# Prologue of an audio tower: the embedding's bias loaded apart, the small weights' totals and scaling moved

### What does this kernel compute?

```python
h = ewma_both_ways(x) @ tokW.T + tok_b                     # embedding, 256 wide
h = h + attention(layernorm(h))                            # wq, wk, wv, layernorm, wo: quantised
h = h + down(silu(gate(layernorm(h))) * up(layernorm(h)))  # quantised, 1024 inside

def weight_quant(w):
    scale = 1.0 / jnp.clip(jnp.mean(jnp.abs(w)), 1e-05, None)
    return jnp.clip(jnp.round(w * scale), -1, 1) / scale
```

### What was edited?

The bias of the embedding (256 of 1152 columns of the vectors) gets a load of its own behind the embedding's weight, with a semaphore that both raise; the other vectors are loaded behind the small weights. TensorE and VectorE wait for that semaphore before the first embedding, and total the small weights behind it (step 7). VectorE scales the small weights at the end of iteration -3, behind the quantisation factors of the first sequence. In iteration -2, TensorE and ScalarE wait for the small weights at step 1 instead of ahead of step 0, and VectorE's totals of gate and up, which stood ahead of step 0, stand at step 2 and step 7.

```diff
--- before.py
+++ after.py
@@ -144,6 +144,7 @@
         SMALL, BIG = (WQ, WK, WV, WO), (WG, WU, WD)
         small_loaded = sem("w_small_loaded")
         big_loaded = [sem(f"w_big_loaded{i}") for i in range(2)]
+        tokens_loaded = sem("w_tokens_loaded")
         vectors_loaded = sem("w_vectors_loaded")
         ident_zero = sem("w_ident_zero")
         constants_set = sem("w_constants_set")
@@ -337,10 +338,13 @@
                 if live(it, MAXIMA):
                     load_shift(0, m, 1 - parity)
                 if isinstance(it, int) and it == -EMBED:
-                    sp.dma_start(w.tokw[:, :], tokw_t).then_inc(vectors_loaded, 16)
-                    sp.dma_start(w.vec[:, :], vectors.broadcast_to((P, vectors.shape[1]))).then_inc(vectors_loaded, 16)
+                    first = VEC["tok_b"][1]
+                    sp.dma_start(w.tokw[:, :], tokw_t).then_inc(tokens_loaded, 16)
+                    sp.dma_start(vec("tok_b"), vectors[:, 0:first].broadcast_to((P, first))).then_inc(tokens_loaded, 16)
                     sp.dma_start(qkv_f, qkv_t.rearrange("(h p) n -> p h n", p=128)).then_inc(small_loaded, 16)
                     sp.dma_start(wo_f, wo_t.rearrange("(h p) n -> p h n", p=128)).then_inc(small_loaded, 16)
+                    sp.dma_start(w.vec[:, first:], vectors[:, first:].broadcast_to((P, vectors.shape[1] - first)))\
+                        .then_inc(vectors_loaded, 16)
                     sp.dma_start(w.qk_bias[:, :], qk_bias).then_inc(vectors_loaded, 16)
 
             run_iterations(sp, iteration)
@@ -470,14 +474,15 @@
                 s, m = it + SCORES, it + MAXIMA
                 if isinstance(it, int) and it == -EMBED:
                     pe.wait_ge(constants_set, CONSTANTS)
-                    pe.wait_ge(small_sums, 4)
-                    nc.tensor.matmul(maxima_ps[:, 0, 0:4], ones, sums[:, 0:4], start=True, stop=True).then_inc(small_total, 1)
-                    pe.wait_ge(vectors_loaded, 48)
-                if isinstance(it, int) and it == -PROJECT:
-                    pe.wait_ge(small_set, 1)
+                    pe.wait_ge(tokens_loaded, 32)
                 if isinstance(it, int) and it == -MAXIMA:
                     pe.wait_ge(big_scaled, 1)
                 for n in range(STEPS):
+                    if isinstance(it, int) and it == -EMBED and n == 7:
+                        pe.wait_ge(small_sums, 4)
+                        nc.tensor.matmul(maxima_ps[:, 0, 0:4], ones, sums[:, 0:4], start=True, stop=True).then_inc(small_total, 1)
+                    if isinstance(it, int) and it == -PROJECT and n == 1:
+                        pe.wait_ge(small_set, 1)
                     slot(2 * n, it)
                     if live(it, MAXIMA):
                         score_for_maximum(n, 0, m, 1 - parity)
@@ -614,9 +619,6 @@
                 nc.scalar.activation(ternary[i], source[i], ACT.Copy, bias=-MAGIC).then_inc(big_done, 1)
 
             def iteration(it, parity):
-                if isinstance(it, int) and it == -PROJECT:
-                    act.wait_ge(small_set, 1)
-                    act.wait_ge(vectors_loaded, 48)
                 if isinstance(it, int) and it == -MAXIMA:
                     make_ternary(WG)
                     make_ternary(WU)
@@ -625,6 +627,9 @@
                     act.dma_start(gu_scratch, gu_b).then_inc(big_saved, 16)
                     act.dma_start(down_scratch, down_b).then_inc(big_saved, 16)
                 for n in range(STEPS):
+                    if isinstance(it, int) and it == -PROJECT and n == 1:
+                        act.wait_ge(small_set, 1)
+                        act.wait_ge(vectors_loaded, 32)
                     slot(2 * n, it)
                     if live(it, SCORES):
                         exps(n, 0, it + SCORES)
@@ -847,18 +852,17 @@
             def iteration(it, parity):
                 if isinstance(it, int) and it == -EMBED:
                     dve.wait_ge(constants_set, CONSTANTS)
-                if isinstance(it, int) and it == -PROJECT:
-                    total_big(WG)
-                    total_big(WU)
                 if isinstance(it, int) and it == 0:
                     dve.wait_ge(big_saved, 32)
                 for n in range(STEPS):
-                    if isinstance(it, int) and it == -EMBED and n == 2:
+                    if isinstance(it, int) and it == -EMBED and n == 4:
+                        dve.wait_ge(tokens_loaded, 32)
+                    if isinstance(it, int) and it == -EMBED and n == 7:
                         total_small()
-                        dve.wait_ge(vectors_loaded, 48)
-                    if isinstance(it, int) and it == -EMBED and n == 7:
-                        scale_small()
+                    if isinstance(it, int) and it == -PROJECT and n == 2:
+                        total_big(WG)
                     if isinstance(it, int) and it == -PROJECT and n == 7:
+                        total_big(WU)
                         total_big(WD)
                     slot(2 * n, it, parity)
                     for u in range(4):
@@ -869,6 +873,8 @@
                         for work, which, stage in extras.get((n, u), ()):
                             if live(it, stage):
                                 work(1 - parity if work is head_factors else which, it + stage)
+                if isinstance(it, int) and it == -EMBED:
+                    scale_small()
                 if isinstance(it, int) and it == -PROJECT:
                     round_big()
 
@@ -998,7 +1004,7 @@
             def iteration(it, parity):
                 o, s, m, c, d = it + OUTPUT, it + SCORES, it + MAXIMA, it + PROJECT, it + EMBED
                 if isinstance(it, int) and it == -MAXIMA:
-                    wait_alone(pool, vectors_loaded, 48, passed)
+                    wait_alone(pool, vectors_loaded, 32, passed)
                     wait_alone(pool, small_set, 1, passed)
                 if live(it, OUTPUT):
                     add_bias(o)
```

### What does the profiler show before the change?

The page is one execution under the profiler, slowest core; times in us unless marked ns, Lnnn a source line. Parts: engine busy times, 40 slices in busy tenths (PEclk is TensorE's granted clock), DMA queues, the critical chain, the costliest instruction groups (busy, mean ns, idle before and its releaser), DMA issues. The chain is left out here.

```text
span 1676.3 us, 38490 instructions
## 1 busy us (share of the span) xinstructions
PE 1512.2 (90%) x10468; PEld 848.1 (51%) x10468; DVE 1471.0 (88%) x3625; ACT 1328.5 (79%) x2597; POOL 1105.2 (66%) x1838
## 2 busy tenths in 40 slices
PE   2689999999999999999999999999994899888986
PEld 1344545545455455555555555555442566666664
DVE  4778999999999999999999999999863799999995
ACT  2358888888888888888888888888774788888885
POOL 2555666666666666666666566666533798889885
PEclk9999999999999999999999999999997899999998
DMA  3433433333333333333433333333311011111111
GB/s 120 139 89 106 114 91 99 106 97 103 103 103 100 89 103 109 89 103 103 114 89 90 104 108 97 102 101 104 87 37 38 15 32 37 37 33 32 36 37 38
DMA packets 115024, 139.69 MB, mean 83 GB/s; under 512 B 8581, under 2 KB 101349, under 8 KB 114466
## 3 DMA queue, kind: packets, MB, share of 16 engines
q1 hardware_dynamic: 113378, 134.43, 28.3%
q10 hardware_dynamic: 1600, 4.72, 0.8%
HBM read 68.81 MB, written 70.31 MB: 83 GB/s over the span
## 5 line engine op out<-in xcount | busy, mean ns | idle before, releaser
L655 DVE TENSOR_REDUCE maxima<-maxima_ps 125x1 f32<-125x375 f32 x1536 | 791.3, 541 | 54.8 <-PE maxima_ps L431 48.1
L509 ACT ACTIVATE probs<-scores_ps 125x750 f32<-125x750 f32 x768 | 594.7, 791 | 56.9 <-PE scores_ps L448 54.2
L431 PE MATMUL maxima_ps<-k_stack,q_stack 96*125 96x375 bf16 x1536 | 547.0, 360 | 40.6 <-DVE maxima L655 26.0
L431 PEld LDWEIGHTS maxima_ps<-k_stack,q_stack 96*125 96x125 bf16 x1536 | 207.3, 136 | 431.9 <-DVE maxima L655 298.5
L448 PE MATMUL scores_ps<-q_stack,k_stack 99*125 99x375 bf16 x1536 | 376.3, 326 | 5.1 <-issue 3.4
L464 PE MATMUL heads_ps<-probs,values 125*32 125x375 f32 x3072 | 322.8, 492 | 0.4 <-ACT heads_sb L516 0.3
L448 PEld LDWEIGHTS scores_ps<-q_stack,k_stack 99*125 99x125 bf16 x1536 | 208.3, 138 | 36.3 <-ACT probs L509 9.1
L1157 PE MATMUL gate_up_ps<-f_gu,f_x_ints_t 128*125 128x512 bf16 x768 | 190.4, 385 | 3.6 <-ACT f_x_ints_t L1234 2.8
L965 POOL TENSOR_TENSOR attn<-attn,w_vec 125x256 f32<-125x256 f32 x96 | 69.8, 727 | 155.2 <-ACT square_junk L558 155.2
L1275 DVE SCALAR_TENSOR_TENSOR f_product<-gate_up_ps,f_gate_up_scale,f_silu 125x512 f32<-125x512 f32 x192 | 136.0, 747 | 11.0 <-ACT f_silu L1216 9.3
L1216 ACT ACTIVATE f_silu<-gate_up_ps,f_gate_up_scale 125x512 f32<-125x512 f32 x192 | 131.5, 685 | 11.0 <-PE gate_up_ps L1157 7.1
(11 more groups left out here) (125 smaller groups left out, 2571.4 us busy)
## 6 DMA issues: line engine op xcount, KB each, us to landing
q_stack<-q_scratch SPq DMA_DIRECT2D x64, 562.5 KB, 4.5
q_scratch<-parts SPq DMA_DIRECT2D x64, 281.2 KB, 3.0
k_stack<-k_scratch SPq DMA_DIRECT2D x64, 281.2 KB, 5.1
q_scratch<-parts SPq DMA_DIRECT2D x64, 187.5 KB, 3.5
out<-f_result SPq DMA_DIRECT2D x32, 375.0 KB
k_scratch<-parts SPq DMA_DIRECT2D x32, 281.2 KB, 3.1
x_sb<-x SPq DMA_DIRECT2D x32, 187.5 KB, 4.5
k_scratch<-parts SPq DMA_DIRECT2D x32, 187.5 KB, 3.6
```

The lines of the kernel that those rows point to most:

```text
L431: nc.tensor.matmul(maxima_ps[0:P, u % 2, 0:T], q_stack[parity][0:ROWS, head, tile_cols(t)], k_stack[parity][0:ROWS, head // 2, :], start=T ...
L509: nc.scalar.activation(probs[:, n % TILES, 2 * k:2 * k + 2, :], scores_ps[0:P, k, :, 0:T], ACT.Exp, scale=float(D) ** -0.5).then_inc(probs ...
L655: nc.vector.tensor_reduce(maxima[:, t, head:head + 1], maxima_ps[0:P, u % 2, 0:T], axis=AX.X, op=ALU.max)\
```

### How fast was the old version?

| what | before |
|---|---|
| time, median of 3 runs (lowest to highest) | 1678.78 us (1675.86 to 1680.1) |
| profiled execution: time, span | 1678.15 us, 1676.3 us |
| PE busy | 1512.2 us (90%) |
| DVE busy | 1471.0 us (88%) |
| ACT busy | 1328.5 us (79%) |
| POOL busy | 1105.2 us (66%) |
| DVE busy from 0 to 12 us | 2.87 us |
| DVE busy from 12 to 25.5 us | 9.09 us |
| PE busy from 0 to 25.5 us | 4.05 us |

### Did it help?

About level: a run takes 0.32% less time than it did.

| | before | after |
|---|---|---|
| time, median of 6 runs (lowest to highest) | 1678.64 us (1675.86 to 1681.0) | 1673.67 us (1670.83 to 1675.23) |
| profiled execution: time, span | 1678.15 us, 1676.3 us | 1672.89 us, 1670.9 us |
| first projection of the first sequence starts | 28.83 us | 22.24 us |
| rounding of the large weights starts | 47.81 us | 42.27 us |
| first maxima of scores start | 57.47 us | 51.93 us |

The ratio of the times is 0.9968 (95% interval 0.9955 to 0.9982), which on 1678.64 us is 5.4 us less, 3.0 to 7.6 by the interval. Whether the gain is over 0.3% is left open by that interval. The engines are busy for as long as before, within 1.0 us each: no work went away, it starts earlier.

What follows compares the result with a forecast made beforehand. The prediction took a chain to bound the prologue, with no engine saturated: first projection 6.8 us earlier, less 1.0 us charged for the large totals, net 5.8 us, giving 1673.0 us, range 1668.0 to 1677.5 us.

Steps and rivals of the forecast that it cites:

- The first projection near 22.0, 6.8 us earlier: Prologue, first sequence: the chain from the small weights' landing sums to a first projection near 22.0 us, 6.8 us earlier.
- The landing was put at 9.8 us: Small weights land at 9.8 us, since 437.5 KB of vectors moved behind them are worth 2.2 us at some 200 GB/s.
- GpSimd's gain was put at the 2.22 us: GpSimd's gain behind ScalarE's squares in the prologue, taken at its length before (21.17 to 23.39), ends at 17.1 us.
- The factors were put at 0.5 us: The quantisation factors, following GpSimd's gain at 17.1 us, take 0.5 us ahead of the scaling.
- the scaling at 4.4 us: VectorE's scaling of the small weights, now behind the factors, takes 4.4 us and ends just before the first projection.
- That ScalarE would not centre before the small weights are there: ScalarE still waits for the small weights, issues the large loads (about 1 us), loads its table (1.28 us), only then centres.
- the embedding done while the small weights travel: First embedding waits only for its own weight and 128 KB of bias, so VectorE and TensorE do it during the transfer.
- The charge of 1.0 us for the second large total: Ahead of the large weights' rounding: one large total hidden, the other (2.2 us) lands on the way; 1.0 us charged.
- 0.7 us for an earlier scan: Before the rounding of the large weights, an earlier scan gives back some 0.7 us against the second large total.
- A shift in the prologue reaches the end: Stages after the prologue are a full pipeline, so a shift in the prologue should reach the end almost whole.
- The strongest way to slower: First large total, inside the second embedding, waits for large loads sharing queues with vectors: about 1685 us; chance of slower 0.05.

### Why was the prediction right?

The main cause is the order of VectorE's and TensorE's work between the landing of the small weights and the first projection. That stretch took 16.81 us before and takes 12.10 us after; with the loads alone changed it took 16.82 us. The rest is the landing itself, 12.02 us before and 10.14 after in one profile each; in the four other kernels with the new loads it was between 9.62 and 10.96 us. Of these 6.59 us, 1.05 are given back to the totals of the large weights, and 5.54 us reach the first maxima; the measured ratio is 0.9968, or 5.4 us.

- **Both reorderings are needed.** Two chains end at the first projection: the tokens' (embed, centre, square, factors, quantise, turn, copy) and the weights' (total, sum, scale). Before, VectorE strung them on one line. With the scaling put back ahead of the factors, the tokens' chain waits for the scaling, and the stretch is 16.62 us. With the totals put back ahead of the embedding, it waits for the totals and the embedding, and the stretch is 16.14 us. Only with both moved do the chains lie beside each other: 12.10 us. With one of the two put back, no more than 0.7 us of the stretch was saved, with both moved 4.7. Both runs kept the rest of the change: the new loads, and the waits for the scaled weights that TensorE and ScalarE had ahead of step 0 of the second iteration and now have at step 1. What that rest is worth beside the two reorderings was not run. The trace of the changed kernel shows that the waits matter: the tokens' turning starts at 19.14, while the weights are scaled until 22.19. With the waits in their old place the turning would come behind the scaling; as turning to projection took 1.76 us before (27.07 to 28.83), the projection would then start near 24.0 (an estimate).
- **The first projection near 22.0, 6.8 us earlier**, was the forecast; it is 22.24, 6.59 us earlier. The chain is the one foreseen, but several of its terms were off and nearly cancelled, and that the sum is within 0.24 us is in part luck. The landing was put at 9.8 us, 2.2 us earlier than before, and came at 10.14, 1.88 us earlier. GpSimd's gain was put at the 2.22 us that it took before and took 1.77 (15.26 to 17.03). The factors were put at 0.5 us and took 0.34 (17.07 to 17.41), the scaling at 4.4 us and took 4.78 (17.41 to 22.19). The gain and the scaling changed their size with what stands beside them: before, GpSimd's gain ran beside VectorE's scaling; now it has VectorE's sums and maxima beside it, and GpSimd's quantisation runs beside the scaling, whose multiplication takes 1.78 us instead of 1.41. That ScalarE would not centre before the small weights are there, although nothing in its data needs them, was the step that kept the forecast from being too good: its table load follows the issue of the large loads at once, at 11.23.
- **The step that missed: the embedding done while the small weights travel.** When they landed at 10.14, only one of its three tiles was through VectorE (9.09 to 9.52); the second followed at 10.83, the third at 13.40. The first product had waited until 7.79 for the bias (125.0 KB in the view of the DMA issues, where the prediction has 128), and the third tile waited behind the maximum over the first tile, which stands before it in VectorE's order and waits for ScalarE's centring. So the totals began at 13.74, 3.6 us behind the landing. That cost nothing here, because the tokens' chain through GpSimd ended last: VectorE still waited 0.53 us for it before the factors.
- **The charge of 1.0 us for the second large total** was 1.05: from the first projection to the rounding it takes 18.98 us in the kernel before and 18.99 with the loads alone, but 20.03, 19.99 and 20.04 in the changed kernel and in the two with one order put back. The number came out, its terms did not: 2.2 us for the total less 0.7 us for an earlier scan make 1.5, and the charge of 1.0 named nothing for the other 0.5. Measured, the totals ahead of the rounding take 2.19 us more (4.47 against 2.28), but the rounding stands only 1.54 us further behind their start (5.77 against 4.23), because VectorE had waited 0.74 us for GpSimd there before and no longer waits; and the totals start 0.49 us sooner behind the first projection (14.26 us instead of 14.75).
- **A shift in the prologue reaches the end.** With 8.86 us of unused sums added, the first maxima came 7.85 us later than in the changed kernel and the time rose by 0.47%, 7.9 us. Over all five variants the time, as the ratio says it, followed the first maxima within about 0.2 us, which is closer than the intervals of the ratios (1.5 us and more to either side) can vouch for.
- **The strongest way to slower**, the first large total waiting for its weights, did not happen: the large loads did share the queues with the vectors (9.7 us to land instead of 7.4), but the gate and up weights were there at 19.8, 4.5 us before their first total began at 24.33.

### What carries over to other kernels?

In a prologue, count from the last transfer to the first instruction that needs two things, and draw both chains to it; what an in-order engine strings together there can be worth more than the transfer's own place (here 4.7 us against 1.9). Put the piece that only the meeting point needs (here the scaling) behind the piece that has other engines behind it (the factors), and expect little from one such move while another still ties the chains (here 0.7 us at most). Where a full pipeline follows, as here, look for the shift in the trace's first rows: the time followed them about one for one, while the intervals of the times were 1.5 us and more to either side.

### What did the runs show of the hardware that was not expected?

**GpSimd's time depends on what VectorE runs beside it.** The same quantisation of the second sequence's tokens took GpSimd 2.35 us beside VectorE's scaling and clipping of the large weights, in the changed kernel, and 1.40 us beside VectorE's sums, in the kernel with four unused sums added. It works both ways: the rounding itself took 9.66 us with GpSimd at work and 7.90 without. Beside the two scans (with the scaling put back ahead of the factors), GpSimd's quantisation of the first sequence took 2.62 us; beside sums, in the kernel before, it took 1.39, and the multiplication of VectorE's scaling, which has it beside it in the changed kernel and takes 1.78 us there, took 1.41 (timeline of the kernel before, 20 to 27 us):

```profile
20.26 1.41 DVE L815 TENSOR_SCALAR resid<-resid,inverse 128x512 f32<-128x512 f32 x4
...
25.53 1.39 POOL L958 TENSOR_SCALAR h_centred<-h_centred,h_small 125x256 f32<-125x256 f32 x3 [2.15 <-DVE h_small L727]
```

The Trainium skill, SBUF — State Buffer, section "Who interferes with whom", says that VectorE and GpSimd share a pair of ports, which `tensor_scalar` on VectorE can take in its two-port modes, that a VectorE instruction with two SBUF inputs contends with a GpSimd instruction that reads SBUF, and that `tensor_reduce` does not contend on trn2. The trace agrees for `tensor_scalar` and `tensor_reduce`: 2.35 us beside the one, 1.40 us beside the other. Which mode VectorE ran in, no trace here shows.

**One profile is not a median.** The profiled execution of the kernel with the totals of the small weights put back ahead of the first embedding took 1673.78 us where its median is 1678.66. It gains 2.86 us between its first maxima and its first exponentials: 94.22 - 55.75 = 38.47 us, against 93.26 - 51.93 = 41.33 us in the changed kernel, and 41.32 us before (98.79 - 57.47). TensorE's transposes of queries and keys in that stretch, in the changed kernel (TensorE's timeline, 60 to 80 us):

```profile
67.63 0.89 PE L366 MATMUL work_ps<-w_ident,qkv_tokens 125*128 125x125 f32 x3 [0.15 <-ACT qkv_tokens L540]
```

and in the kernel with the totals put back:

```profile
71.45 0.54 PE L366 MATMUL work_ps<-w_ident,qkv_tokens 125*128 125x125 f32 x3 [0.33 <-ACT qkv_tokens L539]
```

The same three transposes take 0.89 us in one and 0.54 in the other, at a granted clock that reads 1.00 (2.4 GHz) for both; from 60 to 70 us TensorE had been busy for 9.15 us in the one and for 9.10 in the other. The second kernel's clock falls later. In its view of busy time by stretch (stretch, its length, then busy us of PE, PEld, DVE, ACT and POOL, granted clock, DMA share, GB/s):

```profile
86.00:100.00 14.00, 9.90 (x35) 5.06 (x38) 8.32 (x19) 4.49 (x7) 11.75 (x15) 0.50 0.31 77
```

From 82 to 104 us it is 0.50 (1.2 GHz). The profile with the four added sums has both as well, 0.54 us for the transposes at 75.45 and a granted clock of 0.50 from 84 us on. What makes the difference between executions was not tried. The profiles of the kernel before and of the changed kernel have the same 41.3 us in that stretch, and so do those with the loads alone and with the scaling put back (39.4 with the added sums); so it takes no part in the 5.54 us, which are there ahead of it.
